# Cross-attention and FFN block: the log ratio normalised inside Ln, the squares of F split between two stages

**Profile.** The page is one execution under the profiler, slowest core; times in us unless marked ns, Lnnn a source line. Parts: engine busy times, 40 slices in busy tenths (PEclk is TensorE's granted clock), DMA queues, the critical chain, the costliest instruction groups (busy, mean ns, idle before and its releaser), DMA issues.

```text
span 266.2 us, 5757 instructions
## 1 busy us (share of the span) xinstructions
PE 205.8 (77%) x1703; PEld 176.7 (66%) x1703; DVE 221.6 (83%) x860; ACT 203.0 (76%) x731; POOL 158.5 (60%) x203
## 2 busy tenths in 40 slices
PE   2568766654598778887599999999999999998101
PEld 1467554433486666665499999999999899997000
DVE  2789999998879999999623788999999999989952
ACT  4499999998669999997946667787787777776321
POOL 2375766666758566565173556666666777755550
PEclk9997799995569999999999999999999999999655
DMA  6955555530000000000066148799998888986898
GB/s 134 247 154 160 158 159 160 156 91 1 1 0 2 2 0 5 0 2 0 2 69 77 15 55 92 93 139 139 128 126 122 123 126 124 129 127 99 134 138 179
DMA packets 53472, 24.44 MB, mean 92 GB/s; under 512 B 10944, under 2 KB 53312, under 8 KB 53440
## 3 DMA queue, kind: packets, MB, share of 16 engines
q0 software_dynamic: 16896, 8.39, 29.9%
q1 hardware_dynamic: 36112, 15.48, 22.8%
q10 hardware_dynamic: 432, 0.20, 0.6%
HBM read 9.37 MB, written 4.19 MB: 51 GB/s over the span
## 4 chain that ended last, share of the span: by engine, by line
PE 45%; DVE 24%; ACT 19%; DMA 5%; issue 4%; POOL 2%; SPq 0%; DVEq 0%; POOLq 0%
PE bank L894 21%; ACT TQK L423 6%; ACT TQK L439 6%; DVE q_c L673 6%; DVE F L696 6%; DVE LN_c L681 6%; PE bank L884 6%; PE bank L885 5%; PE bank L886 5%; DMA LN_c<-in_ctx_dram 3%; ACT PV L434 3%; ACT vT_c L428 2%; PE bank L911 2%; DMA F<-rows 2%; PE bank L839 1%
## 5 line engine op out<-in xcount | busy, mean ns | idle before, releaser
L894 PE MATMUL bank<-W2T,TQK 128*128 128x128 f32 x512 | 67.5, 278 | 0.2 <-ACT TQK L515 0.2
L894 PEld LDWEIGHTS bank<-W2T,TQK 128*128 128x128 f32 x512 | 64.5, 191 | 4.6 <-issue 0.6
L515 ACT ACTIVATE TQK<-bank,b1c 128x512 f32<-128x512 f32 x64 | 43.8, 686 | 21.6 <-PE bank L886 21.5
L344 POOL TENSOR_SCALAR q_c<-TQK,GAINK,SHIFT 128x128 f32<-128x128 f32 x64 | 34.3, 549 | 18.7 <-PE bank L859 18.1
L326 POOL TENSOR_TENSOR xrstd<-xvar,pow_c 128x4 f32<-128x4 f32 x16 | 16.8, 1052 | 23.0 <-DVE xvar L601 23.0
L884 PE MATMUL bank<-hTh,W1h 128*128 128x512 f32 x64 | 29.1, 455 | 1.6 <-DVE hTl L769 1.6
L385 POOL TENSOR_TENSOR ovar<-sso,eps_c 128x4 f32<-128x4 f32 x16 | 3.1, 193 | 41.4 <-ACT TQK L529 41.4
L885 PE MATMUL bank<-hTl,W1h 128*128 128x512 f32 x64 | 25.4, 397 | 0.0
L886 PE MATMUL bank<-hTh,W1l 128*128 128x512 f32 x64 | 25.2, 394 | 0.0
L793 PE MATMUL bank<-ident,LN_c 128*128 128x128 f32 x64 | 12.6, 329 | 15.8 <-DMA LN_c<-in_ctx_dram 15.8
L839 PE MATMUL bank<-PV,E_c 64*64 64x129 f32 x256 | 18.5, 285 | 7.9 <-ACT E_c L474 7.9
(11 more groups left out here) (117 smaller groups left out, 621.1 us busy)
## 6 DMA issues: line engine op xcount, KB each, us to landing
F<-rows POOLq DMA_DIRECT2D x32, 256.0 KB, 4.9
LN_c<-in_ctx_dram SPq DMA_DIRECT2D x16, 256.0 KB, 3.1
X<-in_x_dram SPq DMA_DIRECT2D x16, 256.0 KB, 3.4
out_dram<-F SPq DMA_DIRECT2D x16, 256.0 KB, 5.0
LN_c<-in_L_xattn_W_dram SPq DMA_DIRECT2D x1, 256.0 KB, 6.5
lT_c<-in_L_xattn_W_dram SPq DMA_DIRECT2D x1, 256.0 KB, 4.8
LN_c<-LN_c SPq DMA_TRANSPOSE x16, 4.3
E_c<-in_L_xattn_W_diff_dram ACTq DMA_DIRECT2D x1, 64.0 KB, 3.1
```

The lines of the kernel that those rows point to most:

```text
L344: last = pool.tensor_scalar(tile(diff_c, k, i), all_tile(TK, k, i), per_tile(GAINK, k, i, 1), per_tile(SHIFT, k, i, 1), ALU.mult, ALU.add)
L515: act.activation(buf(hid_c, m, HB * C)[:, j * C:(j + 1) * C], M1_B[j % 2][:, :], ACT.Gelu, bias=b1c[:, j:j + 1]).then_inc(gelu_ready, 1)
L894: last = pe.matmul(M2_B[m.buf][:, i * D:(i + 1) * D], buf(hid_c, m, HB * C)[:, j * C + i * D:j * C + (i + 1) * D], W2T[:, j * D:(j + 1) * ...
```

**Starting point.**

| what | value |
|---|---|
| median of 3 | 268.82 us |
| profiled execution, its own time | 267.95 us |
| its span | 266.2 us |
| PE / DVE / ACT / POOL busy | 205.8 / 221.6 / 203.0 / 158.5 us |
| L464 Ln, 128x1024, mean of one in 95 to 165 us | 1241 ns |
| L491 squares, starts of the four of a chunk | 106.92, 107.22, 107.51, 107.80 us; the next Ln at 108.09 us |
| L464, start in two neighbouring steps | 104.67 and 108.09 us |
| stage three, L515 last gelu, L539 copy, L543 copy, L515 next step's first gelu, starts | 192.97, 193.56, 195.13, 195.89 us |

**Computes.**

```python
def _prob(x):
    x = jnp.tanh(x) * 0.499 + 0.5
    return jnp.clip(x / (jnp.sum(x, axis=-1, keepdims=True) + EPS), EPS)
q_prob, k_prob = _prob(q), _prob(k)
log_ratio = jnp.log(q_prob) - jnp.log(k_prob)
sid = jnp.einsum('bnd,bmd->bnm', q_prob - k_prob, log_ratio)
attn = jax.nn.softmax(-sid / D ** 0.5, axis=-1)
f_diff = (v - jnp.einsum('bnm,bmd->bnd', attn, v)) @ W_diff.T + b_diff + q
h = _layernorm(f_diff, ln_g, ln_b)          # needs the mean square of f_diff per token
mlp = jax.nn.gelu(h @ W1.T + b1, approximate=False) @ W2.T + b2
out = _layernorm(mlp + f_diff, ln_g, ln_b)  # then x + out, and an fp8-quantised FFN with its residual
```

**Change tried.** Ln's own scale and bias per token now apply the ratio of the norms on the q side, so that Ln(ratio * (0.499 tanh + 0.5)) comes out at once; the two sides are two sets of Ln calls, and the subtraction is one plain operation per chunk. VectorE makes two more small vectors per set of norms, and the Ln of the ratios is dropped. Squares of F are done in stage two for chunks 0 to 3 only; step n of stage three squares chunk n + 4, and GpSimd takes the power for each pair of chunks.

```diff
-        EARLY = NC - 2
+        EARLY, NORMS = 4, NC - 2
...
+        def ln_side(side, k):
+            at = (2 * k.buf + side) * C
+            return LN_c[:, at:at + G * D]
...
                     pool.wait_ge(x1_var, k.n + 1)
                     wait(pool, xq_ready, k.n - 1)
                     pool.tensor_tensor(buf(xrstd, k, G), buf(xvar, k, G), pow_c[:, 0:G], ALU.pow).then_inc(x1_rstd, 1)
-
-
-            late = slice(EARLY * G, NC * G)
-            pool.wait_ge(fvar_ready, NC)
-            pool.tensor_tensor(VARF[:, late], VARF[:, late], eps_c[:, :], ALU.add).then_inc(feps_ready, 1)
-            pool.wait_ge(feps_ready, 1)
-            pool.tensor_tensor(RSTDF[:, late], VARF[:, late], pow_c[:, :], ALU.pow).then_inc(frstd, 1)
+                k = at(-4)
+                if k.live and k.buf == 1:
+                    pool.wait_ge(fvar_ready, k.n + 1)
+                    pair = slice((k.n - 1) * G, (k.n + 1) * G)
+                    pool.tensor_tensor(VARF[:, pair], VARF[:, pair], eps_c[:, :], ALU.add).then_inc(feps_ready, 1)
+                    pool.wait_ge(feps_ready, k.pair - EARLY // 2 + 1)
+                    pool.tensor_tensor(RSTDF[:, pair], VARF[:, pair], pow_c[:, :], ALU.pow).then_inc(frstd, 1)
+
 
             pool.wait_ge(rows_ready, 1)
             run_steps(pool, NC, 4, phase3)
...
                 wait(act, m1_ps, HB * (h.n - 1))
                 act.activation(buf(hTh, h), HT_B[:, :], ACT.Copy).then_inc(hi_ready, 1)
 
+            def squares(k):
+                act.wait_ge(f_ready, k.n + 1)
+                for i in range(G):
+                    last = act.activation(all_tile(TK, k, i), all_tile(F, k, i), ACT.Square,
+                                          scale=float(D) ** -0.5, accum_out=per_tile(VARF, k, i, 1))
+                last.then_inc(fvar_ready, 1)
+
             def phase2(at):
                 k = at(0)
                 if k.live:
                     wait(act, lr_ready, k.n - 1)
                     wait(act, lT_ps, k.n - 1)
-                    act.activation(LN_c[:, k.buf * 2 * C:(k.buf + 1) * 2 * C].rearrange("p (s c) -> p s c", s=2),
-                                   tanh_both(k), ACT.Ln, bias=half_c[:, 0:1], scale=TANH_GAIN).then_inc(ln_ready, 1)
-                if is_chunk(k, 0):
-                    act.wait_ge(norms, 2)
-                    act.activation(LRATIO[:, :], NRATIO[:, :], ACT.Ln).then_inc(lratio, 1)
+                    act.activation(ln_side(1, k), chunk(TK, k), ACT.Ln, bias=half_c[:, 0:1], scale=TANH_GAIN)
+                    if k.n == 0:
+                        act.wait_ge(norms, 1)
+                    if k.n == NORMS:
+                        act.wait_ge(norms, 2)
+                    for i in range(G):
+                        last = act.activation(ln_tile(0, k, i), all_tile(TQ, k, i), ACT.Ln,
+                                              bias=per_tile(LNSHIFT, k, i, 1), scale=per_tile(LNGAIN, k, i, 1))
+                    last.then_inc(ln_ready, 1)
                 k = at(2)
                 if k.live:
 
...
                 k = at(3)
                 if is_chunk(k, NC - 2):
                     upper_half(Chunk(0, 0, 0, NC))
-                if k.live:
-                    act.wait_ge(f_ready, k.n + 1)
-                    for i in range(G):
-                        last = act.activation(all_tile(TK, k, i), all_tile(F, k, i), ACT.Square,
-                                              scale=float(D) ** -0.5, accum_out=per_tile(VARF, k, i, 1))
-                    last.then_inc(fvar_ready, 1)
+                if k.live and k.n < EARLY:
+                    squares(k)
                 if is_chunk(k, EARLY - 1):
                     cols = slice(0, EARLY * G)
                     act.wait_ge(fvar_ready, EARLY)
...
                     last.then_inc(ovar_ready, 1)
                 gelu(2)
                 gelu(3)
+                v = at(-4)
+                if v.live:
+                    squares(v)
                 if c.live:
                     act.wait_ge(xq_ready, c.n + 1)
                     if c.n > 1:
...
                 dve.tensor_scalar(HALFK[:, cols], rnorm[:, 1], TANH_SHIFT, None, ALU.mult).then_inc(halfk_ready, 1)
                 dve.tensor_scalar(GAINK[:, cols], rnorm[:, 1], -TANH_GAIN, None, ALU.mult)
                 dve.tensor_scalar(GAINQ[:, cols], rnorm[:, 0], TANH_GAIN, None, ALU.mult)
-                dve.tensor_tensor(NRATIO[:, cols], norm[:, 1], rnorm[:, 0], ALU.mult)
+                dve.tensor_tensor(NRATIO[:, cols], norm[:, 1], rnorm[:, 0], ALU.mult).then_inc(ratio_ready, 1)
                 dve.wait_ge(halfk_ready, part + 1)
                 dve.scalar_tensor_tensor(out=SHIFT[:, cols], in0=rnorm[:, 0], scalar=TANH_SHIFT, in1=HALFK[:, cols],
-                                         op0=ALU.mult, op1=ALU.subtract).then_inc(norms, 1)
+                                         op0=ALU.mult, op1=ALU.subtract)
+                dve.wait_ge(ratio_ready, part + 1)
+                dve.tensor_scalar(LNGAIN[:, cols], NRATIO[:, cols], TANH_GAIN, None, ALU.mult)
+                dve.tensor_scalar(LNSHIFT[:, cols], NRATIO[:, cols], TANH_SHIFT, None, ALU.mult).then_inc(norms, 1)
                 dve.wait_ge(norms, part + 1)
 
             def phase1(at):
...
                                                         in1=tile(diff_c, k, i), op0=ALU.mult, op1=ALU.add)
                     last.then_inc(diff_ready, 1)
                     dve.wait_ge(ln_ready, k.n + 1)
-                    if is_chunk(k, 0):
-                        dve.wait_ge(lratio, 1)
-                    for i in range(G):
-                        last = dve.scalar_tensor_tensor(out=ln_tile(1, k, i), in0=ln_tile(0, k, i),
-                                                        scalar=per_tile(LRATIO, k, i, 1), in1=ln_tile(1, k, i),
-                                                        op0=ALU.add, op1=ALU.subtract)
+                    last = dve.tensor_tensor(ln_side(1, k), ln_side(0, k), ln_side(1, k), ALU.subtract)
                     last.then_inc(lr_ready, 1)
                 k = at(2)
                 if k.live:
...
 
             def phase3(at):
                 h, mlp, o, x1, q, y = at(0), at(1), at(2), at(3), at(4), at(6)
-                if is_chunk(h, 2):
-                    dve.wait_ge(frstd, 2)
+                if h.live and h.n >= EARLY:
+                    dve.wait_ge(frstd, 1 + (h.n - EARLY) // 2 + 1)
                 if h.live and not is_chunk(h, 0):
                     take_h(h)
                 if mlp.live:
```

More of the change, by code:

```diff
@@ L106, in xattn_ffn_kernel @@
         NRATIO = sb("NRATIO", [P, T])
-        LRATIO = sb("LRATIO", [P, T])
+        LNGAIN = sb("LNGAIN", [P, T])
+        LNSHIFT = sb("LNSHIFT", [P, T])
         VARF = NRATIO
@@ L181, in tile @@
             return t[:, k.buf * C + i * D:k.buf * C + (i + 1) * D]
[L183 to L187, removed]
         def ln_tile(side, k, i):
@@ L237, in xattn_ffn_kernel @@
         vT_ps, vT_sb, P_ps, P_sb = sem("vT_ps"), sem("vT_sb"), sem("P_ps"), sem("P_sb")
-        norm_step, halfk_ready, norms, lratio = sem("norm_step"), sem("halfk_ready"), sem("norms"), sem("lratio")
+        norm_step, halfk_ready, ratio_ready, norms = (
+            sem("norm_step"), sem("halfk_ready"), sem("ratio_ready"), sem("norms"))
         kpart, ln_ready, diff_ready, lr_ready = sem("kpart"), sem("ln_ready"), sem("diff_ready"), sem("lr_ready")
@@ L340, in phase2 @@
                     wait(pool, dT_ps, k.n - 1)
-                    if is_chunk(k, EARLY):
+                    if is_chunk(k, NORMS):
                         pool.wait_ge(norms, 2)
@@ L652, in phase1 @@
                     last.then_inc(q_ready, 1)
-                if is_chunk(r, EARLY - 1):
-                    take_norms(0, EARLY, 0)
+                if is_chunk(r, NORMS - 1):
+                    take_norms(0, NORMS, 0)
                     dve.wait_ge(b1_ps, 1)
@@ L659, in _ @@
             run_steps(dve, NC, 3, phase1)
-            take_norms(EARLY, NC, 1)
+            take_norms(NORMS, NC, 1)
             def take_h(h):
```

**Effect.** New time over old: 1.0146, so slower.

The changed kernel takes 273.01 us (271.74 to 273.87, 4 runs) beside 268.84 us (268.77 to 269.47, 4 runs): ratio 1.0146, 95% interval 1.0095 to 1.0197: slower, by 1.5%. In a second set of runs the same two gave 272.04 and 268.42 us, ratio 1.0141 (1.0084 to 1.0199). The profiled execution took 273.87 us with a span of 271.6 us; it is the longest of its four.

A forecast was written before the change was run, and what follows sets the result against it. Stage two was taken as bound by ScalarE in four steps with squares, then VectorE at 3.05 us; stage three by TensorE. Terms +1.5 - 4.1 - 1.1, written as about -3.9 us, gave 264.8 us, range 262.5 to 267.5.

The forecast's parts named there:

- Five Ln instead of one cost 0.2 to 0.5 us more: ScalarE's step in stage two: one 1024-column Ln becomes one of 512 and four of 128, estimated 0.2 to 0.5 us more.
- The four steps that keep squares: ScalarE 3.7 us, 1.5 us lost in all: Stage two's four steps with squares: ScalarE becomes the limit at 3.7 us; with small Ln and Exp over early variances, 1.5 us lost.
- Nine later steps fall to VectorE's 3.05 us, 4.1 us won: Stage two's nine steps after those with squares: VectorE sets 3.05 us, each 0.45 us shorter, 4.1 us won.
- 1.1 us won at the end of stage two, by taking the squares away: End of stage two: squares, Ln and Exp no longer precede the last exponential; a scores matmul is still awaited, 1.1 us won.
- Two more vector operations per set of norms cost 0.3 us at the start, given back by the shorter subtraction: At the start: two more vector operations per set of norms cost 0.3 us, given back by the shorter first subtraction.
- Stage three absorbs the squares: Stage three, bound by TensorE: squares need 1.17 us of ScalarE per 7.2 us step, behind the last gelu; nothing counted.
- The strongest way to the other side: Twelve steps where squares, copies and gelu hold TensorE up 0.4 us each, small Ln 0.3 us each: 270.0 us; slower 0.07.

**Why the prediction was wrong.**

The forecast was 264.8 us (262.5 to 267.5), a gain of 4; the kernel became 3.6 to 4.2 us slower. Its three terms, +1.5 - 4.1 - 1.1, make -3.7 us and not the -3.9 written there, which changes nothing below. The main cause is the cost of Ln on ScalarE. The change replaced one Ln of 1024 columns per chunk, 1.04 us from its start to the next start, by one of 512 and four of 128 columns with scale and bias per token, 2.16 us. With the moved squares and the single subtraction kept and only the Ln put back to one call (the ratio of norms left out), the kernel took 263.47 us; with the Ln part of the change alone, all squares staying in stage two, it took 279.38; with the squares moved alone it took 268.16, like the kernel before. The steps of the prediction, each said in short, and what was measured:

- *Five Ln instead of one cost 0.2 to 0.5 us more*: this is the step that failed. It was an estimate made without a row for a small Ln; it measured 1.11 to 1.12 us. A 128-column Ln with two per-token operands takes 0.39 us from start to start; in a kernel that was the changed one but for a constant scale and one constant bias column in these calls, it took 0.29 us, and the whole kernel 267.24 us. So of the 1.11 us, 0.37 is the scale column and 0.74 the split. The Trainium skill, "ScalarE: Activation LUTs", section "What ACT_TABLE_LOAD costs", puts an activation with immediate operands at 186 ns + 0.833 ns per column, each per-partition operand at about 93 ns more, and the overlap of neighbours at about 93 ns. For 128 columns and two such operands this makes, as an estimate, 479 ns; the shortest in the trace of the changed kernel is 478 ns. For the single 1024-column Ln with its one bias column the estimate is 1132 ns; the shortest is 1135 ns in the kernel before and 1131 with one Ln and the moved squares. The page and the traces agree.
- *The four steps that keep squares: ScalarE 3.7 us, 1.5 us lost in all*: right that ScalarE becomes the limit, wrong in size through the same term. The steps measured 4.54 us (3.43 + 1.11) instead of 3.43, and 5.17 us where the small Ln and Exp over the variances come in. From the second exponential to the sixth that is 19.19 us (18.79 in a second profile) instead of 14.24, 4.6 to 5.0 us lost.
- *Nine later steps fall to VectorE's 3.05 us, 4.1 us won*: not won. Without squares ScalarE still needs 3.37 us, since 1.11 us of Ln took the place of 1.17 us of squares: the eight steps that follow took 27.63 us in one profile and 26.99 in another, beside 27.44. VectorE sank from 24.75 to 20.05 us busy in 25 and waited. With one Ln the late steps are 3.08 us, so the forecast for VectorE itself was near. What VectorE's shorter list did bring came at the end: in the kernel before it ran at 3.55 us per step (F from 76.96 to 119.59 us over 12 steps) behind ScalarE's 3.43, and the last two exponentials took 7.66 us to come; in the changed kernel it keeps up and they take 4.94. This 2.7 us, and 0.9 to 1.1 us by which the second exponential follows the first sooner, are what is set against the 4.6 to 5.0.
- *1.1 us won at the end of stage two, by taking the squares away*: not found where the squares are moved alone; from the W1l operation of VectorE that ends stage one to its hTl operation that opens the MLP it took 68.73 us beside 68.59. Removing the squares ahead of the last exponential brought that forward by 0.3 us, but VectorE's own list at the end (an F, the first h, the mean of a row, the last F) was as late as before.
- *Two more vector operations per set of norms cost 0.3 us at the start, given back by the shorter subtraction*: they and their waits cost 0.56 us up to the first q_c operation of stage two (the difference of the probabilities), and the five Ln of the third chunk, which stand ahead of the first exponential on ScalarE, held it up by another 0.65 us. The shorter subtraction gave nothing back: the first exponential stands 1.21 us later behind stage one.
- *Stage three absorbs the squares*: right for its steady steps. TensorE is busy 90.00 of 90 us beside 89.89, its late steps are 7.22 us in both kernels, and ScalarE rose from 65.7 to 75.9 us busy. From hTl to the end the first profile has 136.10 us beside 136.24. The second has 138.00, and 1.55 us of that stands in the first steps, where TensorE's clock fell.
- The strongest way to the other side was put in stage three, at 270.0 us, with small Ln of 0.3 us. It named a part of the right cause, but with too small a price for the small Ln (they took 0.39 us each) and with a loss in stage three that did not come.

Sum in the first profile, from the end of stage one on: entry +1.21, exponentials +1.49, end of stage two +0.44, stage three -0.14, together +3.0 us; in the second profile +3.7. So in the second profile stage two accounts for 1.9 us and the fallen clock at the start of the MLP for most of the other 1.8. Whether the change provokes that fall stays open: the first profile lacks it, and the kernel with only the squares moved has it too (137.55 us from hTl to the end). In the first profile a fallen clock in stage two is 0.65 us of the 3.0. Neither is the main cause, since putting the one Ln back took 8.6 to 9.5 us off the changed kernel.

**What to carry to other kernels.**

Count a ScalarE call by its distance to the next start and by its operands, not by columns: 512 columns cut in four calls with scale and bias per token took 1.55 us where their share of one long call was about 0.5. Folding a normalisation into an activation's scale and bias is cheap only if the number of calls stays (the scale column alone cost 0.09 us per call here); if it cuts a call per tile on an engine without idle time, compare it with the vector work that it saves, here 0.4 to 0.5 us per chunk against 1.11. Where two engines are both full, price the work added to each before the work removed from either.

**What the runs showed of the hardware.**

TensorE's granted clock fell in the middle of the work in several executions, at places that differ. In the first profile of the changed kernel TensorE was busy 8.66 of 14 us from 82 to 96 us at a clock of 1.00; from 99 to 103 us the mean clock was 0.69, so part of it ran at 1.2 GHz instead of 2.4, 16 score matmuls took 1.12 us instead of 0.69, and one step of 4.02 us stands among steps of 3.37. In its second profile the clock fell twice. The fall near 93 us cost nothing, since ScalarE set the 5.17 us of that step in both profiles; the other lies where the MLP begins, and from its first to its third hTl that took 12.40 us instead of 10.85. The first profile, busy us by stretch:

```profile
core 0: us, PE busy (x) PEld busy (x) DVE busy (x) ACT busy (x) POOL busy (x), PEclk, DMA share, GB/s
82.00:96.00 14.00, 8.66 (x130) 7.05 (x128) 10.06 (x35) 14.00 (x52) 8.37 (x15) 1.00 0.00 1
99.00:103.00 4.00, 2.97 (x34) 2.52 (x35) 2.02 (x8) 4.00 (x11) 0.31 (x1) 0.69 0.00 0
```

The falls in stage two go with the split Ln. All four profiles of kernels with five Ln per chunk have at least one between 86 and 120 us; in the three with one Ln the clock was 1.00 from 82 to 121 us. Each of these falls came right after TensorE had stood idle for 1.8 to 2.4 us waiting for an exponential; with one Ln it never waited that long there (0.7 us in most steps of the kernel before, 1.28 at most). But five idle times of 1.7 to 1.8 us in the two profiles of the changed kernel were not followed by a fall, so the idle time alone does not tell when the clock falls. What it costs depends on the chain: in the kernel with the Ln part alone the clock was 0.73 on average from 95 to 120 us and ScalarE's steps stayed at 4.54 us.

Stage one ended between 61.1 and 63.8 us in the five profiles of kernels that have the changed kernel's code there, so a difference of 2 us in that stage between single executions says nothing here.
